# Cross-attention: the value matmuls of a head pair in one block a slot later, with two sets of probability tiles and the shift row made by a whole-array matmul in a score bank

### Which function is being tuned?

```python
Q = (query @ Wq.T + bq).reshape(B, Nq, H, D).transpose(0, 2, 1, 3)
K = (key @ Wk.T + bk).reshape(B, Nkv, H, D).transpose(0, 2, 1, 3)
V = (value @ Wv.T + bv).reshape(B, Nkv, H, D).transpose(0, 2, 1, 3)
scores = jnp.einsum('bhqd,bhkd->bhqk', Q, K) * SCALE
scores = scores / temperature
attn = jax.nn.softmax(scores, axis=-1)
out = jnp.einsum('bhqk,bhkd->bhqd', attn, V)
```

### What does the change do?

A unit's twelve value matmuls now stand in one block, at the end of the slot after its score slot (PLAG = LAG + 1), instead of three groups of four. The probability tiles exist twice, by the parity of the pair. The shift row is made by a matmul with 128 columns of weights (zeros but for one column) into the third score bank, after the first score block, and waits for that bank's exponentials of the unit before. The miscellaneous matmuls move ahead of the third score block, and ScalarE's copies of their bank follow in the same slot.

```diff
     LAG = 2
     SUM_AT, K_AT, V_AT = 1, (2, 3, 4), (5, 6, 7)
     SCORES, PV, MISC = 3, 6, 7
+    SHIFT = SCORES + KBANKS - 1
+    PLAG = LAG + 1
     Q = 2 * SEQ
-    SHIFT = KBANKS - 1
     with Stage(nc, name) as g:
         wk, wv, bk = g.sb("wk", [D, D]), g.sb("wv", [D, D]), g.sb("bk", [D, 1])
         ctx = [g.sb(f"ctx{i}", [D, KEYS]) for i in range(2)]
@@ -508,14 +509,14 @@
         ks = [g.sb(f"kstack{i}", [STACK, PAIRS, KEYS], BF16) for i in range(2)]
         qs = [g.sb(f"qstack{i}", [STACK, PAIRS, Q], BF16) for i in range(2)]
         vs = [g.sb(f"v{i}", [CH, CHUNKS, PAIRS, 2 * PR]) for i in range(2)]
-        pt = [g.sb(f"probs{i}", [CH, CB, Q]) for i in range(KBANKS)]
+        pt = [[g.sb(f"probs{i}_{k}", [CH, CB, Q]) for k in range(KBANKS)] for i in range(2)]
         mx3 = [g.sb(f"mx3_{i}", [Q, KBANKS]) for i in range(2)]
-        nmx = [g.sb(f"nmx{i}", [Q, 1], BF16) for i in range(2)]
+        nmx = [g.sb(f"nmx{i}", [Q, D], BF16) for i in range(2)]
         pv = [g.sb(f"pv{i}", [D, PAIRS, 2, SEQ]) for i in range(2)]
         att = g.sb("att", [48, PAIRS * SEQ])
         identb, sumq = consts["identb"], consts["sumq"]
         S = {n: g.sem(n) for n in (
-            "weights_loaded", "rows_loaded", "ones_set", "ctx_loaded0", "ctx_loaded1", "k_ps", "k_f32", "k_rounded", "v_ps",
+            "weights_loaded", "rows_loaded", "ones_set", "shift_set", "ctx_loaded0", "ctx_loaded1", "k_ps", "k_f32", "k_rounded", "v_ps",
             "v_copied", "q_loaded0", "q_loaded1", "max_ps", "bank_max", "unit_max", "shift_ps", "shift_row",
             "score_ps", "probs", "pv_ps", "pv_copied", "sum_ps", "summed", "bias_loaded_sums_stored")}
         k_stacked = [[g.sem(f"k_stacked{i}_half{j}") for j in range(2)] for i in range(2)]
@@ -555,19 +556,21 @@
                              start=True, stop=True)
             m.then_inc(S["score_ps"], 1)
 
-        def pv_matmul(e, u, b, j, k, first_unit):
-            e.wait_ge(S["probs"], u * KBANKS + k + 1)
-            if k == 0 and not first_unit:
+        def pv_matmul(e, u, b, j, first_unit):
+            e.wait_ge(S["probs"], (u + 1) * KBANKS)
+            if not first_unit:
                 e.wait_ge(S["pv_copied"], u)
-            for c in range(CB):
-                m = e.matmul(bank[PV][32 * c:32 * c + 2 * PR, 0:Q], vs[b][:, k * CB + c, j, :], pt[k][:, c, :],
-                             start=(k == 0), stop=(k == KBANKS - 1))
+            for c in range(CHUNKS):
+                m = e.matmul(bank[PV][32 * (c % CB):32 * (c % CB) + 2 * PR, 0:Q], vs[b][:, c, j, :], pt[j % 2][c // CB][:, c % CB, :],
+                             start=(c < CB), stop=(c >= CHUNKS - CB))
             m.then_inc(S["pv_ps"], 1)
 
-        def shift_matmul(e, u, j):
+        def shift_matmul(e, u, j, first_unit):
 
             e.wait_ge(S["unit_max"], u + 1)
-            e.matmul(bank[SHIFT][SHIFT_ROW:SHIFT_ROW + 1, 0:Q], nmx[j % 2][:, :], identb[0:Q, 0:Q],
+            if not first_unit:
+                e.wait_ge(S["probs"], (u - 1) * KBANKS)
+            e.matmul(bank[SHIFT][:, 0:Q], nmx[j % 2][:, :], identb[0:Q, 0:Q],
                      start=True, stop=True).then_inc(S["shift_ps"], 1)
 
         def sum_matmul(e, b):
@@ -582,26 +585,30 @@
             b, j = w // PAIRS, w % PAIRS
             seq, u = i * 2 + b, i * UT + w
             lb, lj, lu = (w - LAG) % UT // PAIRS, (w - LAG) % PAIRS, u - LAG
-            pb, pj, pu = (w - LAG - 1) % UT // PAIRS, (w - LAG - 1) % PAIRS, lu - 1
+            pb, pj, pu = (w - PLAG) % UT // PAIRS, (w - PLAG) % PAIRS, u - PLAG
             more = not (last and b == 1)
-            for k in range(KBANKS):
-                if k == 0:
-                    if j % (PAIRS // 2) == 0:
-                        e.wait_ge(k_stacked[b][j // (PAIRS // 2)], (i + 1) * KDMA)
-                    if j == 0:
-                        e.wait_ge(S[f"q_loaded{b}"], (i + 1) * QDMA)
+
+            def maxima(k):
                 if not (first and w == 0):
                     e.wait_ge(S["bank_max"], (u - 1) * KBANKS + k + 1)
-                    if k == SHIFT:
-                        e.wait_ge(S["shift_row"], u)
                 e.matmul(bank[k][0:Q, 0:KB], qs[b][:, j, :], ks[b][:, j, k * KB:(k + 1) * KB],
                          start=True, stop=True).then_inc(S["max_ps"], 1)
+
+            def scores(k):
                 if not (first and w < LAG):
                     scores_matmul(e, lu, lb, lj, k, first and w == LAG)
-                if k < 2 and not (first and w < LAG + 1):
-                    pv_matmul(e, pu, pb, pj, k + 1, first and w == LAG + 1)
-                if k == 0 and not (first and w == 0):
-                    shift_matmul(e, u - 1, (j - 1) % 2)
+
+            if j % (PAIRS // 2) == 0:
+                e.wait_ge(k_stacked[b][j // (PAIRS // 2)], (i + 1) * KDMA)
+            if j == 0:
+                e.wait_ge(S[f"q_loaded{b}"], (i + 1) * QDMA)
+            maxima(0)
+            scores(0)
+            if not (first and w == 0):
+                shift_matmul(e, u - 1, j - 1, first and w <= LAG)
+            maxima(1)
+            scores(1)
+            maxima(2)
             if not (first and w == 0):
                 spare_read(e, seq, b, j, first, last)
             if j in K_AT and not last:
@@ -614,9 +621,12 @@
                 e.wait_ge(S["pv_copied"], (seq - 1) * PAIRS)
                 sum_matmul(e, b)
             if not (first and w < LAG):
-                if lj == 0:
+                e.wait_ge(S["shift_row"], u)
+            scores(2)
+            if not (first and w < PLAG):
+                if pj == 0:
                     e.wait_ge(S["v_copied"], (seq + 1) * KBANKS)
-                pv_matmul(e, lu, lb, lj, 0, first and w == LAG)
+                pv_matmul(e, pu, pb, pj, first and w == PLAG)
 
         def spare_read(e, seq, b, j, first, last):
 
@@ -642,15 +652,15 @@
             e.copy(vs[b][:, n * CB:(n + 1) * CB, :, 0:PR],
                    bank[MISC][0:CH, :].rearrange("p (c j r) -> p c j r", c=CB, r=PR)).then_inc(S["v_copied"], 1)
 
-        def exp_bank(e, u, k, first_unit):
+        def exp_bank(e, u, j, k, first_units):
             e.wait_ge(S["score_ps"], u * KBANKS + k + 1)
-            if not first_unit:
-                e.wait_ge(S["pv_ps"], (u - 1) * KBANKS + k + 1)
-            e.activation(pt[k][:, :, :], bank[SCORES + k][0:CH, 0:CB * Q].rearrange("p (c q) -> p c q", c=CB),
+            if not first_units:
+                e.wait_ge(S["pv_ps"], u - 1)
+            e.activation(pt[j % 2][k][:, :, :], bank[SCORES + k][0:CH, 0:CB * Q].rearrange("p (c q) -> p c q", c=CB),
                          ACT.Exp).then_inc(S["probs"], 1)
 
         def pv_copy(e, u, b, j):
-            e.wait_ge(S["pv_ps"], (u + 1) * KBANKS)
+            e.wait_ge(S["pv_ps"], u + 1)
             e.copy(pv[b][:, j, :, :], bank[PV][:, 0:Q].rearrange("p (h q) -> p h q", h=2)).then_inc(S["pv_copied"], 1)
 
         def sum_copy(e, seq):
...
```

ScalarE's slot, and VectorE's writes of the negated maximum:

```diff
+            if not (first and w < PLAG + 1):
+                if cj == 0 and not first:
+                    e.wait_ge(S["sum_ps"], seq - 1)
+                pv_copy(e, cu, cb, cj)
             for k in range(KBANKS):
                 if not (first and w < LAG):
-                    exp_bank(e, u - LAG, k, first and w == LAG)
-                if k == 0:
...
+                    exp_bank(e, u - LAG, j, k, first and w < LAG + 2)
+                if k == 1:
+                    if j == SUM_AT and not first:
                         sum_copy(e, seq - 2)
...
-                if k == 1 and not (first and w < LAG + 1):
...
-                    pv_copy(e, pu, pb, pj)
+                    if j in K_AT and not last:
+                        key_copy(e, seq + 2, K_AT.index(j))
+                    if j in V_AT and more:
+                        value_copy(e, seq + 1, 1 - b, V_AT.index(j))
...
-            e.tensor_reduce(nmx[w % 2][:, :], mx3[w % 2][:, :], AX, ALU.max, negate=True).then_inc(S["unit_max"], 1)
+            e.tensor_reduce(nmx[w % 2][:, SHIFT_ROW:SHIFT_ROW + 1], mx3[w % 2][:, :], AX, ALU.max, negate=True).then_inc(S["unit_max"], 1)
...
+                    e.memset(nmx[b][:, :], 0.0).then_inc(S["shift_set"], 1)
```

More of the change, by code:

```diff
@@ L664, in scalar_slot @@
             seq, u = i * 2 + b, i * UT + w
-            pb, pj, pu = (w - LAG - 1) % UT // PAIRS, (w - LAG - 1) % PAIRS, u - LAG - 1
+            cb, cj, cu = (w - PLAG - 1) % UT // PAIRS, (w - PLAG - 1) % PAIRS, u - PLAG - 1
             more = not (last and b == 1)
+            if not (first and w < PLAG + 1):
+                if cj == 0 and not first:
+                    e.wait_ge(S["sum_ps"], seq - 1)
+                pv_copy(e, cu, cb, cj)
             for k in range(KBANKS):
                 if not (first and w < LAG):
-                    exp_bank(e, u - LAG, k, first and w == LAG)
-                if k == 0:
-                    if j == 0 and not (first and b == 0):
-                        value_copy(e, seq, b, KBANKS - 1)
```

(26 more changed lines are left out.)

### What did one profiled run look like?

The page is one execution under the profiler, slowest core; times in us unless marked ns, Lnnn a source line. Parts: engine busy times, 40 slices in busy tenths (PEclk is TensorE's granted clock), DMA queues, the critical chain, the costliest instruction groups (busy, mean ns, idle before and its releaser), DMA issues. The chain is left out here.

```text
span 3373.9 us, 77071 instructions
## 1 busy us (share of the span) xinstructions
PE 2622.7 (78%) x25656; PEld 1619.0 (48%) x25656; DVE 2072.3 (61%) x4033; ACT 1426.5 (42%) x3034; POOL 1172.3 (35%) x1028
## 2 busy tenths in 40 slices
PE   1101799999999996299526761899999999995896
PEld 0100466666666664155214540566666666663453
DVE  7794577777777775644582221677777777775344
ACT  0100355555555553044212224455555555552342
POOL 3664333333333330099405431333333333320000
PEclk6555799999999997599866665899999999996898
DMA  0001555555565552277210013666555555551212
GB/s 20 22 27 41 114 115 111 113 115 110 116 118 113 112 103 62 63 178 175 70 53 14 16 39 94 119 116 116 112 118 113 113 112 113 113 98 51 84 55 62
DMA packets 238357, 304.48 MB, mean 90 GB/s; under 512 B 107103, under 2 KB 174735, under 8 KB 238271
## 3 DMA queue, kind: packets, MB, share of 16 engines
q1 hardware_dynamic: 238279, 303.50, 42.6%
HBM read 127.79 MB, written 28.17 MB: 46 GB/s over the span
## 5 line engine op out<-in xcount | busy, mean ns | idle before, releaser
L702 DVE TENSOR_REDUCE xa_mx<-bank 112x1 f32<-112x500 f32 x1536 | 1040.6, 678 | 488.1 <-PE bank L597 448.9
L649 ACT ACTIVATE xa_probs<-bank 125x448 f32<-125x448 f32 x1536 | 834.7, 543 | 787.9 <-PE bank L554 787.6
L554 PEld LDWEIGHTS bank<-xa_qstack,xa_kstack 98*125 98x125 bf16 x6144 | 597.4, 138 | 117.1 <-issue 4.6
L597 PE MATMUL bank<-xa_kstack,xa_qstack 98*112 98x500 bf16 x1536 | 645.3, 421 | 5.0 <-issue 4.7
L563 PE MATMUL bank<-xa_probs,xa_v 125*32 125x112 f32 x12288 | 614.9, 272 | 8.9 <-ACT xa_probs L649 7.6
L716 POOL TENSOR_TENSOR xa_krest<-xa_kf,xa_kparts 128x500 f32<-128x500 f32 x186 | 210.7, 1133 | 1142.3 <-DVE xa_kparts L691 1108.4
L554 PE MATMUL bank<-xa_qstack,xa_kstack 98*125 98x112 bf16 x6144 | 596.8, 220 | 0.0
L563 PEld LDWEIGHTS bank<-xa_probs,xa_v 125*32 125x32 f32 x12288 | 244.7, 108 | 279.3 <-ACT xa_probs L649 98.0
L1179 DVE TENSOR_TENSOR ex_weighted<-ex_relu,ex_cB 128x448 f32<-128x448 f32 x264 | 176.9, 671 | 250.6 <-ACT ex_relu L1171 227.2
L597 PEld LDWEIGHTS bank<-xa_kstack,xa_qstack 98*112 98x112 bf16 x1536 | 194.4, 127 | 263.0 <-issue 249.2
L538 PE MATMUL bank<-xa_ctx,xa_wk 128*128 128x500 f32 x384 | 217.8, 650 | 115.2 <-DMA xa_kstack<-in_key_rows 100.8
(11 more groups left out here) (222 smaller groups left out, 2829.1 us busy)
## 6 DMA issues: line engine op xcount, KB each, us to landing
xa_kstack<-xa_kparts SPq DMA_DIRECT2D x1024, 140.6 KB, 4.1
xa_ctx<-in_ctxT SPq DMA_DIRECT2D x64, 750.0 KB, 4.2
ex_cB<-expert_weights SPq DMA_DIRECT2D x68, 448.0 KB, 5.6
xa_qstack<-query_operands SPq DMA_DIRECT2D x64, 168.0 KB
ex_cB<-expert_weights SPq DMA_DIRECT2D x8, 896.0 KB, 4.3
query_operands<-sa_qx SPq DMA_DIRECT2D x64, 84.0 KB
query_operands<-pr_qx SPq DMA_DIRECT2D x64, 84.0 KB
ex_wu<-in_up SPq DMA_DIRECT2D x66, 64.0 KB, 1.8
```

The costliest lines, as they stand in the source:

```text
L554: m = e.matmul(bank[SCORES + k][0:CH, c * Q:(c + 1) * Q], ks[b][:, j, lo:lo + CH], qs[b][:, j, :], start=True, stop=True)
L597: e.matmul(bank[k][0:Q, 0:KB], qs[b][:, j, :], ks[b][:, j, k * KB:(k + 1) * KB], start=True, stop=True).then_inc(S["max_ps"], 1)
L649: e.activation(pt[k][:, :, :], bank[SCORES + k][0:CH, 0:CB * Q].rearrange("p (c q) -> p c q", c=CB), ACT.Exp).then_inc(S["probs"], 1)
L702: e.tensor_reduce(mx3[w % 2][:, k:k + 1], bank[k][0:Q, 0:KB], AX, ALU.max).then_inc(S["bank_max"], 1)
```

### How fast was the old version?

| what | value |
|---|---|
| time, median of 3 runs | 3384.68 us (3380.59 to 3393.03) |
| span of the profiled execution | 3373.9 us |
| TensorE matmul busy | 2622.7 us (78%) |
| VectorE busy | 2072.3 us (61%) |
| ScalarE busy | 1426.5 us (42%) |
| GpSimd busy | 1172.3 us (35%) |
| from 380 to 1100 us (first cross-attention): TensorE, VectorE, ScalarE busy | 716.21, 515.54, 421.02 us |
| granted TensorE clock in that stretch, share of full speed | 0.99 |

### What was expected?

TensorE was taken to set the pace: 2 x (0.17 + 0.08) = 0.50 us saved a slot, times 512 units, is 256 us, or 3129 us. Forecast 3125 us, 8 times in 10 between 3045 and 3205 us.

### What happened to the run time?

Change in run time: -7.5%.

The kernel after takes 3138.35 us (median of 4 runs, 3132.56 to 3139.71) beside 3388.51 us for the kernel before in the same comparison: ratio 0.9255, 95% interval 0.9237 to 0.9273. It is 250 us faster. The profiled span went from 3373.9 to 3137.9 us, 236 us less.

The account below looks back on a forecast made before the run.

Parts of the forecast that it names:

- The fixed price of a passage: On TensorE, going into value matmuls costs 0.08 us extra and leaving them 0.17 us; two fewer a slot save 0.50 us.
- 0.65 us was estimated: On TensorE, the block of twelve value matmuls should take about 3 x 0.16 us plus one wait of 0.17 us.
- The shift row at zero: On TensorE, the shift row leaves the column tiles but gains 127 columns of weights; net effect put at zero.
- The waits against the smaller gains: Third score block waits for the shift row, and that for earlier exponentials; put at about equal to the gains left out.
- the smaller gains that it left out: On TensorE, projections no longer ending in value matmuls and weight loads hidden behind whole-array matmuls; not sized singly.
- The ring that could make it slower: Score block, exponential, shift matmul, row copy expose a 678 ns VectorE reduction every slot: 92 us more, 3477 us; slower 0.04.

### Why was the prediction right, and where it was off?

The main cause of the 250 us is fewer passages on TensorE, which sets the pace of the cross-attention stages. A passage is the way from whole-array matmuls into column tiles (the value matmuls, four side by side on 32 columns each) and back. The 512 slots had three each and now have one (two in the slots with sums, as it seems from the trace). The prediction priced two passages at 0.50 us a slot, 256 us, and forecast 3125 us; the time is 3138 us, inside its range of 3045 to 3205 us. In the trace a slot became 0.47 us shorter.

**The fixed price of a passage.** The prediction read it from the weight load that sits idle for 0.17 us behind value matmuls, and from a score block that takes 0.08 us longer ahead of them. The runs bear it out. From the start of the value matmuls to the next start, 8, 16 and 24 instructions take 0.33, 0.52 and 0.71 us: 0.19 us for each eight, and 0.14 us that do not depend on their number. The way in is 0.32 us against 0.22 us. Together 0.24 us, where the prediction had 0.25 us. That it comes so close is in part luck: the way out is 0.14 us and not the 0.17 us of idle time, so the block took 0.71 us where 0.65 us was estimated, and the way in was 0.10 us and not 0.08 us.

A change of type is a rival, since values are fp32 and scores bf16. It does not explain the price: a score block is followed by an fp32 projection after the same 0.22 us as by bf16 maxima, and the shift row made from one column of weights, bf16 among bf16, has 0.32 us in and 0.14 us out, where the whole-array one has 0.22 and 0.05 us. The Trainium skill, page "TensorEngine Tiling (Array Packing)", section "Key Properties", states that changing the tiling mode, and not only the tile, drains TensorE. This trace agrees: the weight load behind the tiles sits idle for 0.17 us.

**The price in whole runs.** With the value matmuls in two groups, all else as in the kernel after, it takes 3310 us (171 more); in three groups 3491 us (353 more). Those steps are larger than 0.25 us a passage, because each arrangement brought a wait of its own. With three groups behind the three score blocks the first group waits for ScalarE's copy of the value bank (0.30 of 0.71 us a slot). At later places, 3539 us, the shift matmul waits for a late exponential (0.24 of 0.81 us). Taken off, 0.21 and 0.28 us remain for a passage, and 0.26 us with two groups, where the shift matmul comes 0.09 us later. That subtraction is made from the traces; no run had three groups and no new wait.

**Not the lateness.** The rival was that the value matmuls, a slot later and with a second set of probability tiles, no longer wait for fresh probabilities. There was hardly such a wait to save: in the kernel before, from 600 to 1000 us, TensorE sat idle for 0.3 us in all ahead of 2632 value instructions.

```profile
L563 PE MATMUL bank<-xa_probs,xa_v 125*32 125x112 f32 x2632 | 131.3, 271 | 0.3
```

And with three groups, the lateness and the two sets kept, the kernel was slower than the kernel before, though with a wait of 0.30 or 0.24 us a slot that was new. The lateness and the two sets are what allows one block; no run shows that they bring time by themselves.

**The shift row at zero.** Right for the exchange: it cost about 0.05 us more than a value group's own exit before (0.24 + 0.14 against 0.33 us), and 0.05 to 0.09 us now. But only because it became a whole-array matmul as well. With one column of weights, at its new place, the kernel takes 3214 us, 76 more: 0.15 us a slot in the mean for a passage of its own, 0.20 us in slots with a value projection and nothing in those without projections, which wait anyway.

**The waits against the smaller gains.** The prediction put the new waits at about the smaller gains that it left out. This step was sized by guess, and here lies the small miss: a slot gained 0.47 us in the mean and not 0.50 us, 0.03 x 512 = 15 us. The smaller gains were there: a value projection costs 0.88 us instead of 1.03 to the next start, as a score block follows it and no column tile, and the maxima 0.69 us instead of 0.77 for three, with their weight loads behind whole-array matmuls. Slots with a value projection so gained 0.57 us, above the 0.50 us. But slots without projections gained only 0.15 us: their third score block starts 0.65 us behind the maxima where 0.21 us would do, waiting for the shift row, 0.44 x 64 = 28 us in all. Slots with a key projection gained 0.50 us. Slots with sums gained 0.40 us: with 48 columns of weights the sums seem to be a passage of their own, 0.31 us from the maxima into them where a projection starts after 0.21 us, and 1.63 us to the next start whether value matmuls follow, as before, or a score block.

**The ring that could make it slower.** The prediction named the ring from score block to exponential, shift matmul and row copy as the way to 3477 us, with 0.68 us exposed in every slot. A wait for the row copy exists, and is about half as long. The projections and sums stand between the maxima and the third score block, and hide it in seven of eight slots. With them behind that score block, as they stood before, the kernel takes 3286 us, 148 more: the score block then starts 0.54 us behind the maxima in every slot with a value or key projection, 0.33 us of it for the row, and the projection again ends in column tiles. So over half of the gain (148 of 250 us) needs the new order of the projections; the prediction did not say so. Turning VectorE's order round does not help: with the row copied ahead of the first reduction it takes 3156 us, since the reductions end later and the next shift matmul waits for them (0.68 us from its score block instead of 0.22).

Open: how much of the wait in slots without projections could be had back at all. Only VectorE's order was tried, and it moved the wait.

### What carries over to other kernels?

Count how often a loop goes from whole-array matmuls to column tiles and back, and read the fixed price where a group of known size is followed by another: compare groups of 8 and 24, not their busy times. Gather the tiled work in one block, make stray small matmuls whole-array, and let work that nobody waits for stand where the dependence of the new order (here a row copied by VectorE) would be exposed. When a block is moved, look at once at what its buffers wait for: here two of three rearrangements of the value matmuls put TensorE behind ScalarE.

### What did the runs show of the hardware?

A single matmul with one column of weights among whole-array ones cost 0.15 us a slot (3214 against 3138 us), while the same product with 128 columns, all but one of them zero, went through in about 0.05 us to the next start. More weight columns were cheaper than fewer. And in these traces a whole-array weight load hides behind whole-array matmuls, but not behind column tiles, where it sits idle for 0.17 us first: the maxima take 0.21 us to the score block when a score block or the shift matmul stands ahead of them, and 0.25 us behind value matmuls.
